# A table of gated rows without wrapped copies, its stores on two DMA queues

**Trace summary.** The page is one execution under the profiler, slowest core; times in us unless marked ns, Lnnn a source line. Parts: engine busy times, 40 slices in busy tenths (PEclk is TensorE's granted clock), DMA queues, the critical chain, the costliest instruction groups (busy, mean ns, idle before and its releaser), DMA issues. The chain is left out here.

```text
span 2348.1 us, 38747 instructions
## 1 busy us (share of the span) xinstructions
PE 2075.9 (88%) x11032; PEld 1041.5 (44%) x11032; DVE 1431.8 (61%) x3127; ACT 1329.1 (57%) x2442; POOL 941.5 (40%) x989
## 2 busy tenths in 40 slices
PE   8965777676999999999999899999699999469996
PEld 4432344343333334555555333333488887223332
DVE  7962488984444445666666344444487788428888
ACT  6740344324555556777777455555466666257885
POOL 3430000035777771111111677775366666111122
PEclk9986899877999999999999999999799999679998
DMA  7755434425455556555554244442010111023431
GB/s 229 230 137 140 107 95 102 100 68 150 111 121 129 134 115 150 142 138 140 139 140 133 60 95 95 95 95 53 14 40 36 39 39 36 33 64 116 117 108 68
DMA packets 171232, 243.64 MB, mean 104 GB/s; under 512 B 55891, under 2 KB 142004, under 8 KB 167924
## 3 DMA queue, kind: packets, MB, share of 16 engines
q1 hardware_dynamic: 140804, 196.87, 32.9%
q0 software_dynamic: 22912, 32.61, 5.8%
q10 hardware_dynamic: 7408, 12.85, 1.8%
HBM read 157.98 MB, written 77.82 MB: 100 GB/s over the span
## 5 line engine op out<-in xcount | busy, mean ns | idle before, releaser
L1280 ACT ACTIVATE hidden<-hidden_psum,b 128x896 f32<-128x896 f32 x384 | 366.2, 1004 | 306.1 <-PE hidden_psum L1150 304.7
L1338 DVE SCALAR_TENSOR_TENSOR weighted<-y_psum,b,w_bc 128x448 f32<-128x448 f32 x192 | 131.2, 683 | 389.2 <-PE y_psum L1165 375.9
L1150 PE MATMUL hidden_psum<-tokens,w 64*128 64x448 f32 x1536 | 345.6, 569 | 14.8 <-DMA b<-in_b 11.5
L1165 PE MATMUL y_psum<-hidden,w 128*64 128x448 f32 x1536 | 332.2, 554 | 1.6 <-DVE weighted L1338 1.6
L209 ACT ACTIVATE ln_r<-ln_var,eps 128x448 f32<-128x448 f32 x224 | 142.3, 635 | 313.1 <-PE ln_var L198 185.9
L518 POOL DMA_INDIRECT scr_sorted<-moved_rows,position x256 | 259.0, 1012 | 77.7 <-issue 73.1
L1069 POOL DMA_INDIRECT moved_rows<-scr_sorted_out,position x256 | 250.0, 977 | 79.9 <-issue 77.8
L1293 ACT ACTIVATE hidden<-hidden_psum,block_weights 128x256 f32<-128x256 f32 x560 | 220.1, 475 | 91.3 <-PE hidden_psum L1214 91.3
L169 PE MATMUL ln_xc<-X,centre 128*128 128x448 f32 (+1 forms) x448 | 223.3, 582 | 19.0 <-DVE xn L230 7.5
L1150 PEld LDWEIGHTS hidden_psum<-tokens,w 64*128 64x128 f32 x1536 | 133.6, 188 | 197.2 <-ACT hidden L1280 100.6
L220 DVE SCALAR_TENSOR_TENSOR ln_q<-ln_var,ln_rr 128x448 f32<-128x448 f32 x224 | 139.1, 621 | 126.2 <-ACT ln_rr L215 124.9
(11 more groups left out here) (199 smaller groups left out, 3254.9 us busy)
## 6 DMA issues: line engine op xcount, KB each, us to landing
w_bc<-scr_wtok SPq DMA_DIRECT2D x48, 896.0 KB
block_weights<-in_pair_w SPq DMA_DIRECT2D x140, 258.5 KB, 2.8
scr_xn<-xn SPq DMA_DIRECT2D x80, 224.0 KB, 1.9
tokens_plus_y<-scr_xn SPq DMA_DIRECT2D x56, 224.0 KB, 2.6
out<-out_tile SPq DMA_DIRECT2D x56, 224.0 KB, 2.4
X<-in_x ACTq DMA_DIRECT2D x13, 896.0 KB, 6.0
scr_sorted<-zero SPq DMA_DIRECT2D x56, 165.0 KB, 4.3
block_rows<-scr_sorted SPq DMA_DIRECT2D x140, 66.0 KB, 2.5
```

Source lines behind the costliest of these rows:

```text
L1150: mm = pe.matmul(hp[:, s % 2, a, 0:TW], w1[rows_of, s * P:(s + 1) * P], S[rows_of, b, :], start=True, stop=True)
L1165: mm = pe.matmul(yp[C * a:C * a + C, e % 2, 0:TW], w2[:, e, c, :], hs[:, s % (2 * CH0), a, :], start=(c == 0), stop=(c == CH0 - 1))
L1280: act.activation(hs[:, k % (2 * CH0)], hp[:, k % 2, :, 0:TW], ACT.Gelu, bias=b1[:, e, c:c + 1])\
```

**Timings so far.**

- median of 3 runs: 2356.47 us (2356.41 to 2357.71)
- the profiled execution's own time: 2349.94 us
- its span: 2348.1 us
- busy share of the span: TensorE, VectorE, ScalarE, GpSimd: 88%, 61%, 57%, 40%
- busy us in 190 to 227 us: TensorE, VectorE, ScalarE, GpSimd: 18.74, 15.23, 0, 0
- busy us in 227 to 240 us: 0, 1.00, 0, 0
- mean granted TensorE clock (share of full): 0.936 over the span, 0.58 in 190 to 227 us

**Task.**

```python
x5 = x.transpose(1, 0, 2, 3)[None]            # x normalized over its channels
x_l = x5[:, :HALF]                            # HALF = 16
x_r = x5[:, HALF:C_SHIFT]                     # C_SHIFT = 32
x_keep = x5[:, C_SHIFT:]
gate_l = jnp.tanh(_conv3d(_cyclic_pad_t(x_l), w_l, b_l))
gate_r = jnp.tanh(_conv3d(_cyclic_pad_t(x_r), w_r, b_r))
y_l = gate_l * x_l
y_r = gate_r * x_r
y_l = jnp.roll(y_l, -1, axis=2) + (x_l - y_l) # axis 2: the 16 images, cyclic
y_r = jnp.roll(y_r, 1, axis=2) + (x_r - y_r)
y_all = jnp.concatenate([y_l, y_r, x_keep], axis=1)
```

**Change tried.**

`Z` holds the 56 tiles alone. The two stores a strip of the wrapped copies are gone; the two large stores a strip are issued one by SyncE (images of even number) and one by ScalarE (odd), and SyncE waits for all 14. In the third stage the five loads of a window take their first tile modulo 56, and a load that passes the end of the table is issued as two; the count that TensorE waits for is worked out to match.

```diff
-    Z = dram("scr_gated", [NT + 2 * KT, 4 * HALF, TW])
+    Z = dram("scr_gated", [NT, 4 * HALF, TW])
...
-                def pair_rows(j):
-
-                    return z[C * (j % 2):C * (j % 2) + C, j // 2]
+                def store(engine, h):
+
+                    for k in range(KT):
+                        engine.wait_ge(gated, 4 * (k + 1))
+                        engine.dma_start(Z.rearrange("(f h k) c w -> h k c f w", h=2, k=KT)[h, k],
+                                         z[C * h:C * h + C, :, k, :]).then_inc(stored, 16)
...
-                    for k in range(KT):
-                        sp.wait_ge(gated, 4 * (k + 1))
-                        for h in range(2):
-                            sp.dma_start(Z[KT:KT + NT].rearrange("(f h k) c w -> h k c f w", h=2, k=KT)[h, k],
-                                         z[C * h:C * h + C, :, k, :]).then_inc(stored, 16)
-
-                        sp.dma_start(Z[k], pair_rows(NP - 1)[:, k]).then_inc(stored, 16)
-                        sp.dma_start(Z[KT + NT + k], pair_rows(0)[:, k]).then_inc(stored, 16)
-                    sp.wait_ge(stored, 16 * 4 * KT)
+                    store(sp, 0)
+                    sp.wait_ge(stored, 16 * 2 * KT)
...
                         act.activation(gt[0:used, i], gps[0:used, i, 0:TW], ACT.Tanh, bias=gb[0:used]).then_inc(tanhed, 1)
+                    store(act, 1)
...
+            def runs(first):
+
+                m = first % NT
+                k = min(4, NT - m)
+                return [(0, m, k)] if k == 4 else [(0, m, k), (k, 0, 4 - k)]
+
+            def parts(n, left, right):
+
+                return ((C, n, 0, (0, 4 * HALF)), (0, n, 1, left), (HALF, n - KT, 1, right),
+                        (2 * HALF, n + KT, 0, left), (3 * HALF, n, 0, right))
+
+            def loaded_by(n):
+
+                return sum(16 * len(runs(first)) for g in range(n // 4 % 2 * 4, n + 1, 8)
+                           for first in (g, g, g - KT, g + KT, g))
...
-                        def gated(tile_of, a, c0, c1):
-                            return Z[tile_of:tile_of + 4, 2 * HALF * a + c0:2 * HALF * a + c1].rearrange("k c w -> c k w")
-
                         left, right = (0, HALF), (HALF, 2 * HALF)
-                        sp.dma_start(win[C:P, b], Z[n + KT:n + KT + 4].rearrange("k c w -> c k w")).then_inc(z_in[b], 16)
-                        sp.dma_start(win[0:HALF, b], gated(n + KT, 1, *left)).then_inc(z_in[b], 16)
-                        sp.dma_start(win[HALF:2 * HALF, b], gated(n, 1, *right)).then_inc(z_in[b], 16)
-                        sp.dma_start(win[2 * HALF:3 * HALF, b], gated(n + 2 * KT, 0, *left)).then_inc(z_in[b], 16)
-                        sp.dma_start(win[3 * HALF:C, b], gated(n + KT, 0, *right)).then_inc(z_in[b], 16)
+                        for at, first, a, (c0, c1) in parts(n, left, right):
+                            for i, m, k in runs(first):
+                                sp.dma_start(win[at:at + c1 - c0, b, i:i + k], Z[m:m + k, 2 * HALF * a + c0:2 * HALF * a + c1]
+                                             .rearrange("k c w -> c k w")).then_inc(z_in[b], 16)
...
-                            pe.wait_ge(z_in[n // 4 % 2], 80 * (n // 8 + 1))
+                            pe.wait_ge(z_in[n // 4 % 2], loaded_by(n))
```

**Forecast.** The prediction took the table's stores, bound by bytes at 215 GB/s, to hold up the next stage. Removed bytes 7.4 us and second queue 0.5 us made 7.9: 2356.5 - 7.9 = 2348.6 us, range 2344.3 to 2352.3.

**Outcome.** The edit saved 0.52% of the run time.

The changed kernel takes 2340.52 us (2337.09 to 2342.05, 6 runs); the kernel before, run beside it, 2354.14 us (2351.48 to 2357.71, 6 runs). The ratio is 0.9948, with a 95% interval of 0.9935 to 0.9960, so by the ratio the kernel is 12 us faster (9 to 15; the two medians differ by 13.6), where 7.9 were forecast.

A forecast was written before the change was run, and what follows sets the result against it.

The forecast's parts named there:

- What bounds the kernel there: Between gating and second-norm stages nothing computes; TensorE waits 33.8 us for the first table load, first for the table's stores.
- at the same rate: Table stores, bound by bytes, stay at 215 GB/s: 6.42 MB take 29.9 us in place of 37.3.
- a strip's two large stores at 4.3 us: In the gating stage a strip's stores would need 4.3 us, while multiplications come at 3.15 us or less.
- the forecast's term for the bytes: Removing 14 table stores of 112 KB, 1.6 of 8.0 MB, takes off 7.4 us.
- Issuing over two queues relieves no limit: For the table's stores, engines were already nearly full, so a second issuing queue was allowed only 0.5 us.
- The allowance of 240 GB/s for two queues: Faster case for the table's stores: if two queues together reach 240 GB/s, 3 us more go.
- The slower side: Two queues writing the table slow each other to 140 GB/s: stores 46 us, kernel 2365 us; slower given 0.05.
- The loads modulo 56: Next stage's table loads keep their bytes; wrapping needs a few more issues of 0.4 to 0.6 us in SyncE's idle time.

**Why the prediction came out short.**

**What bounds the kernel there: right.** The forecast said that nothing computes between the two stages and that the table's stores set when the next stage starts. The wait fell from 33.8 to 18.5 us, and the time of the kernel followed.

**The step that failed: "at the same rate".** It read DMA slices that were 7 to 9 tenths busy at about 215 GB/s as stores bound by their bytes, and took 1.6 of 8.0 MB off at that rate, 7.4 us. The rate was not a constant: it went from 219 to 291 GB/s with the copies gone, and to 313 with two queues. The forecast had a strip's two large stores at 4.3 us; with one queue and no copies they were issued in 20.42 us for seven strips, 2.9 us each, as fast as the gates came. Busy slices say that packets are under way, not that they move at full rate: the engines moved 198 GB/s at a share of 0.92 when two queues read partitions 0 to 63 only, 219 at 0.87 in the kernel before, and 370 at 1.00 when one queue's stores read all 128 partitions.

**The main cause.** The removal of the two wrapped copies a strip is enough for the whole gain. With that part alone, all stores left on SyncE's queue, the kernel took 2340.0 us against 2340.5 with the whole change and 2353.3 beside it without. Between VectorE's first multiplication of the gating stage and TensorE's first shift matmul, the time fell from 53.1 us (53.6 in a second profile) to 38.8 with the copies gone, and 37.8 with the second queue as well. The copies stood between the large stores on one queue. Each large store reads one half of the partitions, and stores of one half reached 198 GB/s over two queues. The account that fits the runs is that the rate passes this only while stores of both halves are in flight together; it is argued, since what a queue had in flight was not measured. With equal stores that alternate it did (291 GB/s), with the copies between them hardly (219 GB/s). Moved behind the large stores, the same copies cost 7.5 us instead of 14.3, and the large stores ran at 304 GB/s.

**What the 14.3 us by which the copies lengthened this stretch consist of**, in steps, each from a single profile (the first row ran at the pace of the gates, so its 291 GB/s may be less than the queue can do):

| one queue, stores of a strip in KB | GB/s | stretch, us | step |
|---|---|---|---|
| 448 low, 448 high | 291 | 38.8 | |
| 224, 224, 224, 224, halves in turn | 263 | 41.0 | +2.2, more stores |
| 336, 336, 112, 112, halves in turn | 238 | 43.2 | +2.2, unequal |
| 448, 448, 112, 112, halves in turn | 229 | 51.8 | +8.6, 1.6 MB more |
| 448 low, 448 high, 112 high, 112 low (before) | 219 | 53.1 | +1.3, order |

By this table the forecast's term for the bytes was near, 7.4 us forecast and 8.6 in this step, and what it left out is the 5.7 us of the other three. The total of 14.3 stands on firm ground, since the kernel's time fell by 13.3 with it; its parts do not. The medians of the five kernels are 2340.0, 2338.2, 2345.8, 2346.6 and about 2353.5 us, so in them the bytes make 0.8, the unequal sizes 7.5 and the order some 7. The time outside the stretch alone ranged from 2292 to 2301 us over the profiles of all runs. That the place of the copies matters is shown: with the same stores in another order, the copies last, the large ones went at 304 GB/s and the kernel came to 2343.9 us. What unequal sizes and the order within a strip do, the profiles only suggest, and how the queue loses the rate inside is not shown.

**"Issuing over two queues relieves no limit": wrong as said, harmless here.** With the copies kept, a second queue alone raised the stores from 219 to 306 GB/s and the kernel came to 2344.1 us, and there one queue's stores read the low half and the other's the high half all the time. With the copies gone one queue already stores a strip in the 3.15 us in which the gates deliver one, so the second queue has nothing left to give: 38.8 against 37.8 us. The allowance of 240 GB/s for two queues was far too low.

The Trainium skill, "SBUF — State Buffer", section "Door 1: The DMA port swizzle", states that partitions 0 to 63 reach only half of the DMA ports and measured 196 GB/s for them against 328 for all 128 at 1 MiB. The runs here agree on the half, 198 GB/s, though both queues there read the same rows; all 128 partitions gave 370 GB/s over one queue, more than the page's 328. The Trainium skill's "DMA: Bandwidth & Descriptors", section "Issuing engines are not separate DMA queues", states that issuing from several engines saves only the time of issuing. Here it did more, 219 to 306 GB/s with every byte kept; the measurement decides. The likely reason is which partitions are in flight, since two queues on the same half stayed at 198.

**The slower side** had two queues hinder each other down to 140 GB/s, a figure taken from busy slices of the first stage. Nothing of it appeared: 313 GB/s. The figure was misread, too: in the profile page of the kernel before, the third and fourth slices, 117 to 235 us, have 137 and 140 GB/s at a DMA share of five tenths, so these are means with idle time in them, and the fourth slice holds the table's own stores on one queue:

```profile
DMA  7755434425455556555554244442010111023431
```

**The loads modulo 56** were held to be off the path, and are: from the first to the last shift matmul the third stage took 283.8 us before (70 issues of loads) and 281.3 after (72), and 280.8 with 100 issues in the run whose stores read all 128 partitions. All this is within its scatter, 280.8 to 285.0 us over the profiles of all runs.

**What to carry to other kernels.**

A busy DMA share is not a rate limit: divide the bytes of a stretch by its time and compare with the best rate that the same trace or a small run shows for the same packets. Look at which partitions each transfer touches: make it span all 128 (370 GB/s here against 198 for one half), or else keep the two halves in flight together with equal transfers in turn or one queue a half. A small transfer put between large ones may cost twice what it costs behind them (14.3 us against 7.5 here), so count it by what it does to its neighbours and not by its bytes alone.

**What the runs showed of the hardware.**

- Stores of packets of 1792 B to DRAM moved at 198 GB/s from partitions 0 to 63, over two queues; at 291 over one queue with 448 KB stores of the two halves in turn, which was all that the gates delivered; at 306 to 313 with one half on each queue; and at 370 from all 128 partitions over one queue, with the table's tiles in another order.
- A DMA share of 0.83 to 0.92 went with 198 to 263 GB/s, and a share of 1.00 with 313 and with 370, so even a full share does not tell the rate.
- A copy of 112 KB took 1.73 to 2.16 us to issue between large stores. Behind them, on the same queue, it took 0.60 us from the third one on (1.50 and 1.25 us for the first two).
